# Cross attentions with scores issued a half step earlier, joined operand DMAs and constant matmuls in TensorE's waits

### What is the reference?

```python
q = _proj(Wq, bq, x); k = _proj(Wk, bk, c); v = _proj(Wv, bv, c)   # first: rope on q and k
scores = jnp.einsum('bhqd,bhkd->bhqk', q, k) / jnp.sqrt(jnp.float32(kc))
p_attn = jax.nn.softmax(scores, axis=-1)
out = jnp.einsum('bhqk,bhkd->bhqd', p_attn, v)
return _proj(Wo, bo, out)
...
band = jnp.abs(idx[:, None] - idx[None, :]) <= local_size          # second: q, k, v all of x
scores = jnp.where(band[None, None], scores, neg)
attn = jax.nn.softmax(scores, axis=-1)
...
y = jax.nn.relu(o) * encodings
out = jnp.einsum('nit,io->not', y, w_ct) + b_ct[None, :, None]
```

### What was edited?

The second duo's scores of step j+1 are issued right behind QM(j), and the first duo's scores of step j+2 at the end of step j. The projections, splits and loads of keys and queries move with them, the queries' a whole tile ahead. The high and low parts lie in one tile, so that one DMA moves queries and keys together (12 a tile, each with its own semaphore count by step), and one DMA each gathers the denominators and spreads the reciprocals, with the logarithm and exponential on 32 partitions of 1024 instead of 128 of 256. In each step TensorE runs two matmuls of 512 columns on a constant tile ahead of QM, into the PSUM tile that QM fills next, and two ahead of scores_T(j, 0), into that which scores_T fills next. Their results are overwritten.

```diff
 def xattn_orders(second):
 
-    small, scores, out = [("Pk", 0), ("Pq", 0), ("V", 0), ("Pk", 1)], [("S", 0, 0), ("S", 0, 1)], []
+    small = [("Pk", 0), ("Pq", 0), ("V", 0), ("Pk", 1), ("Pq", 1)]
+    scores, out = [("S", 0, 0), ("S", 0, 1), ("S", 1, 0)], []
     for g in range(STEPS):
         p, u = divmod(g, UNITS)
         small += [("QM", g)]
-        if u == 3 and p + 2 < PAIRS:
+        if u == 0 and p + 1 < PAIRS:
+            small += [("V", p + 1)]
+        if u == 1 and p + 2 < PAIRS:
             small += [("Pk", p + 2)]
-        if u == 0 and p + 1 < PAIRS:
-            small += [("Pq", p + 1)]
-        if u == 1 and p + 1 < PAIRS:
-            small += [("V", p + 1)]
+        if u == 2 and p + 2 < PAIRS:
+            small += [("Pq", p + 2)]
         if g + 1 < STEPS:
-            scores += [("S", g + 1, 0), ("S", g + 1, 1)]
+            scores += [("S", g + 1, 1)]
+        if g + 2 < STEPS:
+            scores += [("S", g + 2, 0)]
         if g >= 1:
             out += [("O", g - 1)]
         if u == 3 and p >= 1:
...
         full = sb("full", [P, 2, E])
-        hi = [sb(f"hi{v}", [P, 2, E], F32R) for v in two]
-        lo = [sb(f"lo{v}", [P, 2, E], F32R) for v in two]
+        parts = [sb(f"parts{v}", [P, PARTS, 2, E], F32R) for v in two]
         vw = [sb(f"vw{v}", [P, 2, 2, X_H, ROW]) for v in two]
         qk = [sb(f"qk{v}", [P, UNITS, 2, E], F32R) for v in two]
         qm = sb("qm", [P, E], F32R)
+        spin = sb("spin", [P, 512], F32R)
         mx = [sb(f"mx{v}", [P, 2, P], F32R) for v in two]
         pT = [sb(f"pT{v}", [P, 4, 2 * KW]) for v in two]
         raw = [sb(f"raw{v}", [P, UNITS, E]) for v in two]
-        den = sb("den", [P, E])
-        lnden = sb("lnden", [P, E])
-        rec = sb("rec", [P, E])
+        den = sb("den", [P // 4, UNITS, E])
+        lnden = sb("lnden", [P // 4, UNITS, E])
+        rec = sb("rec", [P // 4, UNITS, E])
         rec_rows = sb("rec_rows", [P, UNITS, E])
         on = sb("on", [P, UNITS, E])
         gated = sb("gated", [P, 2, E])
...
-            def move_operands(c, at, which):
+            def move_operands(c, at, units):
 
                 pair, v = c.body * 2 + at, at % 2
-                waits_apart(sp, core.passed, (lo_ready, 2 * pair + (2 if which == 0 else 1)))
+                waits_apart(sp, core.passed, (lo_ready, 2 * pair + 2))
                 if not (is_first(c) and at < 2):
                     waits_apart(sp, core.passed, (sT_filled, 8 * pair - 8))
-                for u in range(UNITS):
-                    for part, source in enumerate((hi, lo, hi) if which == 0 else (hi, hi, lo)):
-                        sp.dma_start(every_fourth_row(qk[v][:, u, which, :].bitcast(F32), part),
-                                     source[v][ROW * u:ROW * u + ROW, which, :].bitcast(F32))\
-                          .then_inc(ops_loaded[v], 16)
+                for u in units:
+                    for part in range(PARTS):
+                        sp.dma_start(every_fourth_row(qk[v][:, u, :, :].bitcast(F32), part),
+                                     parts[v][ROW * u:ROW * u + ROW, part, :, :].bitcast(F32))\
+                          .then_inc(ops_loaded[v][u], 16)
 
...
                 waits_apart(sp, core.passed, (out_freed, c.number(OUT, "O", 4 * at + 3) + 2))
                 waits_apart(sp, core.passed, (ln_ready, pair))
-                for u in range(UNITS):
-                    sp.dma_start(den[ROW * u:ROW * u + ROW, :], every_fourth_row(raw[v][:, u, :], 1))\
-                      .then_inc(den_loaded, 16)
+                sp.dma_start(den[:, :, :], every_fourth_row(raw[v][:, :, :], 1)).then_inc(den_loaded, 16)
 
             def spread_reciprocals(c, at):
 
                 pair = c.body * 2 + at
                 waits_apart(sp, core.passed, (rec_ready, pair + 1))
                 waits_apart(sp, core.passed, (on_ready, pair))
-                for u in range(UNITS):
-                    sp.dma_start(every_fourth_row(rec_rows[:, u, :], 0), rec[ROW * u:ROW * u + ROW, :])\
-                      .then_inc(rec_loaded, 16)
+                sp.dma_start(every_fourth_row(rec_rows[:, :, :], 0), rec[:, :, :]).then_inc(rec_loaded, 16)
 
             def body(c):
                 for at in two:
-                    if not (is_last(c) and at == 1):
-                        move_operands(c, at + 1, 1)
                     if not second and not is_last(c):
                         waits_apart(sp, core.passed, (small_freed, c.number(SMALL, "V", at) + 1))
                         next_context(c, at + 2)
                     if not (is_first(c) and at == 0):
                         gather_denominators(c, at - 1)
-                    if not (is_last(c) and at == 1):
-                        move_operands(c, at + 1, 0)
-                    if not (is_first(c) and at == 0):
+                        if not (is_last(c) and at == 1):
+                            move_operands(c, at + 1, (0, 1))
                         spread_reciprocals(c, at - 1)
+                        if not (is_last(c) and at == 1):
+                            move_operands(c, at + 1, (2, 3))
                     if second and not (is_first(c) and at == 0) and not (is_last(c) and at == 1):
                         waits_apart(sp, core.passed, (gated_ready, c.body * 2 + at))
                         next_context(c, at + 1)
 
-            move_operands(Clock(orders, 0), 0, 1)
-            move_operands(Clock(orders, 0), 0, 0)
+            move_operands(Clock(orders, 0), 0, range(UNITS))
+            move_operands(Clock(orders, 0), 1, range(UNITS))
             bodies(sp, body)
             final = Clock(orders, PAIRS // 2 - 1)
             gather_denominators(final, 1)
             spread_reciprocals(final, 1)
-            sp.wait_ge(rec_loaded, 64 * PAIRS)
...
+            def keep_warm(slot, count):
+
+                for _ in range(count):
+                    pe.matmul(slot[:, 0:512], ident_r[:, :], spin[:, :], start=True, stop=True, skip_group_check=True)
+
             def queries_and_maxima(c, j):
                 u, v = j % UNITS, (j // UNITS) % 2
+                fill(SMALL, c.number(SMALL, "QM", j))
+                keep_warm(ps_small, 2)
                 pe.wait_ge(scores_freed, c.number(SCORES, "S", j, 1) + 1)
-                fill(SMALL, c.number(SMALL, "QM", j))
                 pe.matmul(ps_small[:, 0:E], ident_r[:, :], qk[v][:, u, 0, :], start=True, stop=False,
                           skip_group_check=True)
...
-                if u == 0 and duo == 0:
-                    pe.wait_ge(ops_loaded[v], 2 * OPERAND_LOADS * (c.body + at // 2 + 1))
+                if duo == 0:
+                    pe.wait_ge(ops_loaded[v][u], OPERAND_LOADS * (c.body + at // 2 + 1))
...
                 for j in range(BODY):
                     at, u = divmod(j, UNITS)
                     more = not (is_last(c) and j == BODY - 1)
+                    yet_more = not (is_last(c) and j >= BODY - 2)
                     queries_and_maxima(c, j)
                     if more:
-                        scores_bands(c, j + 1, 0)
+                        scores_bands(c, j + 1, 1)
+                        scores(c, j + 1, 1)
                     scores_T_room(c, j, 0)
-                    if more:
-                        scores(c, j + 1, 0)
+                    keep_warm(ps_sT[:, 0, :], 2)
                     scores_T(c, j, 0)
                     if not (is_first(c) and j == 0):
                         values(c, j - 1)
-                    if u == 3 and not is_last(c):
+                    if u == 0 and not (is_last(c) and at == 1):
+                        project_v(c, at + 1)
+                    if u == 1 and not is_last(c):
                         project(c, "Pk", at + 2)
-                    if u == 0 and not (is_last(c) and at == 1):
-                        project(c, "Pq", at + 1)
-                    if u == 1 and not (is_last(c) and at == 1):
-                        project_v(c, at + 1)
-                    if more:
-                        scores_bands(c, j + 1, 1)
+                    if u == 2 and not is_last(c):
+                        project(c, "Pq", at + 2)
+                    if yet_more:
+                        scores_bands(c, j + 2, 0)
                     scores_T_room(c, j, 1)
-                    if more:
-                        scores(c, j + 1, 1)
                     scores_T(c, j, 1)
+                    if yet_more:
+                        scores(c, j + 2, 0)
                     if u == 3 and not (is_first(c) and at == 0):
                         output(c, at - 1)
...
             project(first, "Pq", 0)
             project_v(first, 0)
             project(first, "Pk", 1)
-            for duo in two:
-                scores_bands(first, 0, duo)
-                scores(first, 0, duo)
+            project(first, "Pq", 1)
+            for step, duo in ((0, 0), (0, 1), (1, 0)):
+                scores_bands(first, step, duo)
+                scores(first, step, duo)
```

(74 more changed lines are left out.)

### What did one profiled run look like?

How to read it: one execution, slowest core, us unless ns; L and a number is a source line. 1 busy time by engine, 2 the same in 40 slices (tenths; PEclk the granted TensorE clock), 3 DMA queues, 4 the chain that set the end, 5 groups by cost and what they waited for, 6 DMA issues and landing times. The chain is left out here.

```text
span 4852.0 us, 77828 instructions
## 1 busy us (share of the span) xinstructions
PE 4048.0 (83%) x25622; PEld 2767.0 (57%) x25622; DVE 2197.9 (45%) x3687; ACT 1719.4 (35%) x3254; POOL 1293.8 (27%) x2235
## 2 busy tenths in 40 slices
PE   5886888888869296999999999999688888888855
PEld 4564454554449264566666666666455555556855
DVE  7885455444433743444444344443344444443312
ACT  3443333333331010555555555553233333332111
POOL 1222122111210042322222222221344444441033
PEclk8886566666669555999999999998656666666977
DMA  1000111111110134100000000000111111112034
GB/s 45 0 0 13 39 40 41 42 41 41 40 38 29 55 95 116 49 0 0 0 0 0 0 0 0 0 0 1 39 39 38 38 38 38 38 38 68 24 119 132
DMA packets 181889, 166.66 MB, mean 34 GB/s; under 512 B 44706, under 2 KB 171310, under 8 KB 181792
## 3 DMA queue, kind: packets, MB, share of 16 engines
q1 hardware_dynamic: 173072, 145.58, 10.5%
q0 software_dynamic: 8720, 19.81, 1.5%
HBM read 67.05 MB, written 27.00 MB: 19 GB/s over the span
## 5 line engine op out<-in xcount | busy, mean ns | idle before, releaser
L2011 PE MATMUL d_ps_chunk<-d_w_qkv,d_xT 128*128 128x512 f32 x1536 | 714.7, 599 | 0.6 <-ACT d_xT L2094 0.6
L2213 DVE TENSOR_REDUCE d_ss<-d_sq 128x4 f32<-128x512 f32 x256 | 175.3, 685 | 767.0 <-ACT d_sq L2115 767.0
L1128 POOL TENSOR_SCALAR_AFFINE_SELECT e_pT<-e_pT 128x128 f32<-128x128 f32 (+1 forms) x1024 | 336.7, 365 | 496.1 <-ACT e_pT L1045 491.0
L2011 PEld LDWEIGHTS d_ps_chunk<-d_w_qkv,d_xT 128*128 128x128 f32 x1536 | 276.0, 191 | 258.5 <-issue 251.9
L1204 DVE TENSOR_REDUCE b_mx<-b_ps_scores 128x4 fp32r<-128x1024 f32 x256 | 313.2, 1224 | 238.3 <-PE b_ps_scores L925 230.8
L1204 DVE TENSOR_REDUCE e_mx<-e_ps_scores 128x4 fp32r<-128x768 f32 x256 | 245.3, 958 | 365.3 <-PE e_ps_scores L925 363.6
L1045 ACT ACTIVATE b_pT<-b_ps_sT 128x1024 f32<-128x1024 f32 x256 | 261.7, 1022 | 367.4 <-PE b_ps_sT L943 367.4
L1045 ACT ACTIVATE e_pT<-e_ps_sT 128x768 f32<-128x768 f32 x256 | 207.2, 810 | 453.6 <-PE e_ps_sT L943 453.6
L2175 POOL TENSOR_SCALAR d_ms<-d_ss 128x4 f32<-128x4 f32 x256 | 49.5, 193 | 996.7 <-DVE d_qk L2221 625.1
L2111 ACT ACTIVATE d_raw<-d_ps_chunk 128x512 f32<-128x512 f32 x256 | 153.0, 598 | 426.5 <-PE d_ps_chunk L2011 426.1
L2051 PEld LDWEIGHTS d_ps_heads<-d_pn,d_vv 64*128 64x128 f32 x2048 | 246.5, 195 | 98.6 <-issue 73.3
(11 more groups left out here) (299 smaller groups left out, 7616.9 us busy)
## 6 DMA issues: line engine op xcount, KB each, us to landing
b_qk<-b_hi SPq DMA_DIRECT2D x512, 32.0 KB, 1.9
e_qk<-e_hi SPq DMA_DIRECT2D x512, 32.0 KB, 1.9
e_w_gu<-in_moe_w_gu SPq DMA_DIRECT2D x32, 352.0 KB
b_qk<-b_lo SPq DMA_DIRECT2D x256, 32.0 KB, 1.9
moe_rows<-s_rows SPq DMA_DIRECT2D x64, 128.0 KB, 2.0
e_qk<-e_lo SPq DMA_DIRECT2D x256, 32.0 KB, 1.9
d_w_qkv<-in_L1a_w_qkv SPq DMA_DIRECT2D x12, 512.0 KB, 9.3
e_w_gu<-in_moe_w_gu SPq DMA_DIRECT2D x8, 768.0 KB
```

The source lines that it names most:

```text
L1128: cut = pool.affine_select(cols, cols, [[0, 2], [step, count]], ALU.is_ge, 0.0, base=64 if (half, first) == (0, 0) else 0, channel_multipl ...
L2011: mm = pe.matmul(ps_chunk[c % 2][:, :], xT[q.parity][:, k, :], w_qkv[:, k, c * CHUNK:(c + 1) * CHUNK], start=(k == 0), stop=(k == 1))
L2213: dve.tensor_reduce(ss[c % 2][:, :], sq[c % 2][:, :, :], AX.X, ALU.add).then_inc(ss_ready, 1)
```

### What were the times without the change?

| | us |
|---|---|
| median of 3 runs | 4843.34 (4841.78 to 4868.11) |
| the profiled execution | 4853.56 |
| its span | 4852.0 |
| PE busy | 4048.0 (83%) |
| DVE busy | 2197.9 (45%) |
| ACT busy | 1719.4 (35%) |
| POOL busy | 1293.8 (27%) |

### What did the forecast say?

TensorE at a low clock was taken to bound both cross attentions: 1,940 us before, about 1,500 at high clock (440 less), 1,690 with 30% low (250 less). Likeliest gain 340 us: 4,500 us, range 4,330 to 4,760.

### Did it help?

The edit saved 9.5% of the run time.

The changed kernel takes 4,397.24 us (median of 3 runs, 4,385.1 to 4,397.56), against 4,843.34 us before: 446 us less. The ratio of the two is 0.9052, 95% interval 0.9016 to 0.9087, which times 4,843 would be 459 us less (442 to 477). Its page, the 40 slices (109.9 us each here): busy tenths of TensorE, its granted clock, and GB/s of the DMA engines.

A forecast was written before the change was run, and what follows sets the result against it.

The forecast's parts named there:

- the waits for the maxima would go: First cross attention: with scores issued a half step earlier, TensorE's 117 us of waiting for VectorE should largely go.
- the fewer DMAs are off the path: Both cross attentions: the fewer, larger DMAs were held to be off the path; no time was assigned to them.
- TensorE's work at the high level: Both cross attentions: 1,160 us at high clock, 1,440 with added matmuls (1.1 us a step), about 1,500 with leftover waits.
- the stages take 1,940 us before: Both cross attentions before the change: about 8 page slices each, 970 us, so 1,940 us for 256 steps.
- the clock would be low for up to 30% of the time: Both cross attentions: 30% low clock gives 1,690 us, gain 250; always high gains 440; likeliest between, 340 us.
- The other side: Both cross attentions: clock stays near 0.61, added matmuls burden TensorE; stages 2,110 us, kernel about 5,010; slower given 0.12.
- the rival: Cross attentions: order and DMAs give the gain, added matmuls only fill idle time; without them 4,300 to 4,420 us; no chance given.

### Why was the prediction right, and where it was not?

The prediction said that TensorE limits both cross attentions at a low clock, that the change would bring the clock up for most of the time, and that 340 us would go: 4,500 us. It came out at 4,397, 446 us less by the medians (459 by the ratio), inside the range.

**The main cause.** TensorE's granted clock in the two cross attentions rose from 0.63 and 0.62, a mix of its two levels with the lower 1.2 GHz for most of the time, to 0.98, almost throughout at 2.4 GHz, and with it the stages shrank from 920 and 974 us to 724 and 732. Neither half of the change brings the clock up alone. The reordering with the fewer DMAs, without the added matmuls, took 0.936 of the time before, 311 us less, with the clock at 0.55 and 0.71, so that this part of the gain is shorter waits and not clock, in the first stage at least; the added matmuls in the old order took 1.026 of it, with 0.77 and 0.73; both together took 0.905, another 148 us less than the reordering alone.

**Why the added matmuls need the reordering.** The clock fell, most often, right behind one long idle stretch of TensorE, and the low time was then far longer than the wait. With the added matmuls in the old order the queue issued the DMAs of the softmax denominators behind twelve operand DMAs; ScalarE waited for them, TensorE waited 3 us for the exponential, and the clock then stood at its low level for about 14 us, the added matmuls notwithstanding. Over 687 us of the first stage all twelve waits of 2.4 us or more had such a fall behind them. With the changed kernel's scores put back to their old places, both cases stand in one kernel. In its first stage no wait was over 0.6 us from 506 to 1225 us, and the clock was at 1.00 all that time. In its second, waits of about 2 us for VectorE's division came once a tile, the clock was at 0.73, low for up to 68 us behind one wait (though not behind every one), and the stage took 1,000 us instead of 732. The longest waits of TensorE that the waits view lists for the changed kernel are 1.4 us in the first stage and 0.9 in the second; the clock still fell behind six of the 29 waits for divided outputs of the first stage (1.23 to 1.38 us each) and behind one of 0.88 us in the second, but was back at 1.00 after less than 4 us. The Trainium skill, "TensorE: Matmul & The Clock Gate", section "HAM oscillation — how this bites in real kernels", describes a loop whose wait for data once a tile sends the clock down again in every tile. The traces here agree in kind, with the waits of 3 and 2 us just given, but the clock did not fall in every tile.

**What the added matmuls do.** They did not prevent the fall behind most waits of 2 us or more. A difference shows in the time that the clock needed to come back. Without them, in the new order, nine waits of 2.10 to 2.26 us in the first stage were each followed by some 50 to 100 us at the low level, with TensorE busy for over 90% of it; with them, the falls behind waits of 1.37 us lasted less than 4 us. The waits in the two kernels are not equally long, so how much of this is the matmuls and how much the shorter waits is not shown.

**Step: the waits for the maxima would go, 117 us in the first stage.** Right: no such wait is left in the list after. By itself this is not the gain: without the added matmuls the first stage lost only 74 us: TensorE's idle time in it went from 157 to 62 us, but the clock from 0.63 to 0.55, and its busy time rose from 763 to 784 us.

**Step: the fewer DMAs are off the path.** Wrong. Split up again they cost 68 us, and 36 us without the added matmuls. The prediction had looked at the queue as a load and not at who waits for an item behind others in it. At the start of the first stage TensorE waited 11.7 us (15.1 without the added matmuls) for a context tile queued behind 48 operand DMAs; after that a tile of the stage took 0.8 us more, with two early waits of 2.3 and 2.5 us for the divided outputs, each with the clock low for about 7 us behind it. In the second stage the same split cost 3 us. Operand, denominator and reciprocal DMAs were split together, so which of them costs the 0.8 us a tile is open.

**Step: TensorE's work at the high level, 1,160 us, plus the added matmuls, 1,440, plus waits, 1,500.** Nearly right in sum, 1,456 us of stage, and partly by luck, since two terms were wrong in opposite ways. TensorE was busy for 637 and 682 us, 1,319 together, and not 1,440; it waited for 137 us, and not 60. The added matmuls, taken at 1.1 us a step or 280 us, are one mis-sized term. Going from four to six a step added 103 us of busy time, 0.20 us each, so four in 256 steps some 207 us. In time they cost less, as part of them falls into waits: 68 us for these 512, 0.13 us each, and so some 136 us for four a step. Both are estimates that the first four cost as the fifth and sixth.

**Step: the stages take 1,940 us before.** They took 920 and 974, 1,894. The prediction read 16 slices of the page. This is 46 us too much, and the 1,500 after are 44 too much, so the two nearly cancel in the gain: 440 us for a clock that is high throughout, 438 in the traces. That agreement is luck too.

**Step: the clock would be low for up to 30% of the time, hence 340 us instead of 440.** Too cautious. At 0.98 the case that the prediction gave for a clock that is high throughout is what was measured. The hedge was about the right risk: with one added matmul at each place instead of two the clock was 0.81 and 0.92 and the gain 380 us (0.0785 of 4,843) instead of 459.

**The other side: the clock stays low and the added matmuls are then work on the limiting engine, 5,010 us.** Close to it came the added matmuls in the old order, 4,964 us, though with a clock of 0.77 and 0.73. It did not come here, as far as the traces show, because the same change removed the long waits.

**What the rival would have.** Had the order alone been the gain, the kernel without the added matmuls would have been as fast as the change or faster; it was 148 us slower. From that and their price of about 136 us, what the added matmuls give back through the clock is some 280 us, an estimate.

**What stays open.** Moving the denominators' DMAs to the front of the old queue did not test the stall by itself, since TensorE then waited for operands, some 5 us a tile in the first stage and up to 7 in the second, and the kernel took 1.025 of the time before. Its clock was 0.71 and 0.66, higher than before in spite of these waits, so the length of the longest wait does not set the clock alone. The new lead of the projections with all 32 DMAs, or the joined DMAs without it, was not run in the old score order. The run with the scores put back also moved VectorE's division behind the second maxima; how much of the second stage's 268 us is the order on TensorE, and how much that division, was not separated.

### What carries over to other kernels?

When TensorE runs at a mixed clock, look in the timeline for its longest idle stretch in each round of the loop and for who ends it, not at the mean busy share; shorten that one first, then try to fill what is left with matmuls on constant data into a PSUM tile that is about to be overwritten. Test the filling with one count below and one above: it paid only with the long waits gone (2.6% slower without that), two a step were too few, six cost 68 us more than four. DMAs that look cheap in sum can count where several are issued ahead of one that an engine waits for: 48 operand DMAs ahead of a context tile cost a wait of 11.7 us, and four reciprocal DMAs took 2.4 us to issue where one took 0.47.

### What did the runs show of the hardware that was not expected?

- A busy share near 1 at the low level does not bring the clock up: with nothing added the first stage had a window of 100 us at 92.6% busy and a clock of 0.53, and one of 102 us at 95% busy and 0.50. Two added matmuls of 128 rows by 512 columns in each step brought the stage to 0.81, four to 0.98.
- After waits of 1.96, 2.47 and 2.97 us, in three kernels with added matmuls, the clock stood low for about 17, 7 and 14 us, with TensorE busy nearly all the while; in the changed kernel, after waits of 1.37 and 0.88 us, for less than 4. The longest low stretches behind one wait of about 2 us were 68 us with added matmuls (scores put back, second stage) and about 100 us without. What sets the length was not isolated: in one kernel four waits of about 2 us were followed by no fall, by 17 us, by 3 us, and by another fall.
